# Logits of tile 20, second half, moved ahead of the accumulation of tile 18 in TensorE's order (vision tower with soft mixture of experts)

## The chip, the cores and the metric

One Trainium2 chip, one of its cores. The metric is the device time of one execution in microseconds (us), lower is better.

## The reference, cut to what matters

```python
h = tokens(x)                                   # 64 images x 37 tokens = 2368 tokens of 256
h = layernorm(h + gated_attention(h))           # 8 heads, no softmax
# soft mixture of experts, 64 experts x 32 slots = 2048 slots
logits  = (einsum('tzd,ed->tze', h, phi_w) + phi_b).reshape(t, z, 64, 32)
D       = softmax(logits, axis=3)               # over the 32 slots of an expert
C       = softmax(logits, axis=2)               # over the 64 experts
X_tilde = clip(einsum('tznp,tzd->npd', D, h))   # dispatch: sums over all tokens
X_tilde = tanh(layernorm(X_tilde))
Y_tilde = einsum('npd,ndH->npH', X_tilde, expert_w) + expert_b
h = layernorm(h + einsum('tznp,npH->tzH', C, Y_tilde))
```

## The kernel before, in words

Every engine has an instruction stream of its own, written out by hand, and the streams meet only at semaphores. The first 400 us or so make the tokens and the attention; they are not touched. Then comes the **dispatch stage**, on which the change lies, and after it the **combine stage**.

The dispatch stage goes twice over the 2368 tokens, which are TT = 19 tiles of 128: tiles n = 0 to 18 are the first pass (the first 1024 slots), n = 19 to 37 the second (the other 1024). In a pass, PSUM banks 4 to 7 gather the sum over its 19 tiles. The work of one tile n:

- `logits(n, i)`, i = 0 and 1 (TensorE, line 1446): two matmuls each, 512 slots per half. In the second pass tile n writes the banks n % 2 and n % 2 + 1, an odd tile its upper bank first. So bank 1 is shared by neighbours, and `logits(n, 1)` waits for semaphore `l_sub` to say that VectorE is done with tile n - 1; `logits(n, 0)` asks only for tile n - 2.
- `dispatch(n)` on VectorE: the maxima per expert of each half (`bank_maxima`, line 973, twice), the maxima per slot position (line 979), the two subtractions (lines 984 and 991; the end of 991 is `l_sub`), in the second pass two small ones (1014, 1015), then sums and reciprocals (997, 998). The sums wait for ScalarE's exponential (`m_exp`).
- `dispatch(n)` on ScalarE: the two exponentials (lines 680 and 684) and in the second pass a small one (691).
- `normalise(n)` on GpSimd (line 503): makes the dispatch weights, `m_dn`.
- `accumulate(n)` on TensorE (line 1458, 8 matmuls): adds the tile into banks 4 to 7. At the first and the last tile of a pass there is one more small matmul per bank (line 1456 opens the sums, line 1461 closes them).

After tile 18 ScalarE copies the four finished banks out (`take_slots`, line 698), and `accumulate(19)` may open each bank again only after its copy (`x_cp`). In ScalarE's stream these four copies stand between the exponentials of tile 19 and those of tile 20. From tile 20 on, VectorE also works on the statistics of the copied slots, four times (`slot_stats`, lines 1033 to 1046), and TensorE on the transposes and products of the first eight expert groups (lines 1470 and 1480). SyncE stores each tile's logits to DRAM and loads expert weights, each issue placed behind a tile of this stage. The combine stage (from about 663 us) reads the stored logits back (lines 1064 to 1084), turns them (1490) and multiplies them (1499).

TensorE's order around the seam of the passes is written out in two loops:

```python
            for n in range(TT):
                ...
                elif n + 2 > TT:
                    logits(TT + 1, 0)
                accumulate(n)
            for n in range(TT, HALF_TILES):
                if n + 1 < HALF_TILES:
                    logits(n + 1, 1)
                if n > TT:
                    accumulate(n - 1)
                if n + 2 < HALF_TILES:
                    logits(n + 2, 0)
```

so that it reads: logits(20, 0), accumulate(18), logits(20, 1), logits(21, 0), logits(21, 1), accumulate(19), logits(22, 0), logits(22, 1), accumulate(20), and so on.

Of the kernel before, what the change touches and what calls it, by code (L numbers as in the profile page):

```python
# [6 lines left out]
def vit_tower_kernel(nc, x, tok_w, tok_b, cls_token, pos_embed, gamma, w_qkv, b_qkv, w_a, b_a,  # L7
# [37 lines left out]
    TT = -(-TOK // NP)  # L45
# [8 lines left out]
    with ctx:  # L54
# [86 lines left out]
        def of_group(a, g):  # L141
            _, i, n = GROUPS[g]
            return a.rearrange("p b t -> p (b t)")[:, i * T:(i + n) * T]
# [118 lines left out]
        HALF_TILES = 2 * TT  # L262
# [6 lines left out]
        def need(eng, semaphore, value):  # L269

            if value > 0:
                eng.wait_ge(semaphore, value)
# [12 lines left out]
        def logit_bank(n):  # L285

            return 2 * (n % 2) if n < TT else n % 2

        def logit_order(n):
            return (0, 1) if n < TT or n % 2 == 0 else (1, 0)  # L290
# [975 lines left out]
        def _(pe):  # L1266
# [167 lines left out]
            def logits(n, i):  # L1434

                half, t = n // TT, n % TT
                s = logit_order(n)[i]
                if half == 0:
                    pe.wait_ge(h_cp, (1 if t == 0 else EARLY) if t < EARLY else TT)
                if n == 0:  # L1440
                    pe.wait_ge(v_ev, NG)
                need(pe, l_sub, n - 2 + 1 if half == 0 or i == 0 else n - 1 + 1)
                bank = PS[:, logit_bank(n) + s, :]
                cols = slice(half * HS + s * BANK, half * HS + (s + 1) * BANK)
                for k in range(KD):
                    ins = t_.matmul(bank, h1T[:, t, k], phiT[:, k, cols], start=k == 0, stop=k == KD - 1)  # L1446
                ins.then_inc(m_lg, 1)

            def accumulate(n):
                half, t = n // TT, n % TT  # L1450
                pe.wait_ge(m_dn, n + 1)
                for b in range(4):
                    if t == 0:
                        if half:
                            pe.wait_ge(x_cp, b + 1)
                        t_.matmul(PS[:, 4 + b, :], zeros3[0:1], bias3[0:1, 0:BANK], start=True, stop=False)
                    for j in (2 * b, 2 * b + 1):
                        ins = t_.matmul(PS[:, 4 + b, (j % 2) * D:(j % 2 + 1) * D], dn[n % 2][:, j * NP:(j + 1) * NP],  # L1458
                                        h1[:, t, :], start=False, stop=False, skip_group_check=True)
                    if t == TT - 1:  # L1460
                        ins = t_.matmul(PS[:, 4 + b, :], zeros3[0:1], bias3[0:1, 0:BANK], start=False, stop=True)
                        if b < 3:
                            ins.then_inc(x_acc, 1)
                ins.then_inc(m_x, 1)

            def transpose_slots(j, bank):
                pe.wait_ge(e_th, j + 1)
                need(pe, e_tc, j - 1)
                for k in range(KD):
                    ins = t_.transpose(PS[:, bank, k * NP:(k + 1) * NP], xs[:, j, k * NP:(k + 1) * NP], ident)  # L1470
                ins.then_inc(e_tr, 1)

            def experts(j, bank, at=0):
                pe.wait_ge(e_tc, j + 1)
                pe.wait_ge(d_we[j % WEB], 32 * (j // WEB + 1))
                need(pe, e_cp, j - 1)
                for k in range(KD):
                    for e in range(EC):
                        rows = slice(e * SL, (e + 1) * SL)
                        ins = t_.matmul(PS[rows, bank, at:at + D], xtT[j % 2][:, k, rows], we[j % WEB][k][:, e], start=k == 0,  # L1480
                                        stop=k == KD - 1, skip_group_check=True)
                ins.then_inc(e_mm, 1)
# [97 lines left out]
            for n in range(TT):  # L1580
                if 0 < n and n + 2 < TT:
                    for i in range(2):
                        logits(n + 2, i)
                elif n + 2 == TT:
                    for i in range(2):
                        logits(TT, i)
                elif n + 2 > TT:
                    logits(TT + 1, 0)
                accumulate(n)
            for n in range(TT, HALF_TILES):  # L1590
                if n + 1 < HALF_TILES:
                    logits(n + 1, 1)
                if n > TT:
                    accumulate(n - 1)
                if n + 2 < HALF_TILES:
                    logits(n + 2, 0)
                if n in EXPERT_TILE:
                    j = EXPERT_TILE.index(n)
                    need(pe, e_cp, j)
                    transpose_slots(j, 3)  # L1600
                if n - 1 in EXPERT_TILE:
                    experts(EXPERT_TILE.index(n - 1), 3, D)
# [46 lines left out]
```

## Time and profile before

| | us |
|---|---|
| median of 3 runs | 855.84 |
| lowest and highest of them | 855.74, 856.72 |
| the profiled execution, its own time | 856.47 |
| its span, first to last instruction | 854.8 |
| TensorE (matmul) busy | 816.5 |
| VectorE busy | 698.6 |
| ScalarE busy | 347.0 |
| GpSimd busy | 225.9 |

The profiled execution is one execution of its own, beside the three runs. A row of the time line merges neighbouring instructions of one line: start, duration to the end of the last, engine, line, and in brackets how long the engine stood idle before it and which instruction released it. PE is TensorE, DVE VectorE, ACT ScalarE, POOL GpSimd. A TensorE row counts each fp32 matmul as two records, so one `logits(n, i)` is "x4" and one `accumulate(n)` has "x16" of line 1458. The end of a merged row is modelled and runs past the start of the next; the pitch from start to start is what one piece of work takes.

### The profile page before, as it was taken

How to read it: one execution, taken by the hardware profiler on the slowest of the kernel's cores; microseconds unless marked ns; L12 is line 12 of the kernel's file. 1: busy time of each engine (PE TensorE's matmuls, PEld its weight loads, DVE VectorE, ACT ScalarE, POOL GpSimd, SP SyncE). 2: the span in 40 equal slices, each digit the busy share in tenths (PEclk: the TensorE clock that was granted, in tenths of full speed). 3: DMA queues.
4: the chain of work that ended last, by engine and by line, in shares of the span. 5: the costliest groups of instructions: out<-in, count | busy, mean ns of one | idle time of the engine just before them, and what ended most of it. 6: DMA issues, size and time to landing. Idle time of an engine off the chain costs nothing. (4 is left out here: it accounts for less than half of the span.)

```text
span 854.8 us, 11293 instructions
## 1 busy us (share of the span) xinstructions
PE 816.5 (96%) x4170; PEld 576.6 (67%) x4170; DVE 698.6 (82%) x1160; ACT 347.0 (41%) x530; POOL 225.9 (26%) x181
## 2 busy tenths in 40 slices
PE   6999989999999999989999998999989899999997
PEld 5887666566566667846666664655656488888886
DVE  1438989989999995478999978999998699989982
ACT  2468786845852322362222233333232422222221
POOL 4320000011002111122222222322315356556562
PEclk9999999999999999999999999999999999999999
DMA  6610020000000120325354621352526633433400
GB/s 195 173 57 1 1 99 1 1 12 6 3 12 12 35 91 17 102 70 188 132 173 132 151 85 50 114 181 99 173 102 218 229 124 120 158 111 119 158 13 23
DMA packets 46205, 79.93 MB, mean 94 GB/s; under 512 B 6329, under 2 KB 34503, under 8 KB 46151
## 3 DMA queue, kind: packets, MB, share of 16 engines
q1 hardware_dynamic: 46151, 79.21, 27.9%
q8 instruction: 34, 0.56, 0.3%
q14 instruction: 20, 0.16, 0.1%
HBM read 54.43 MB, written 24.77 MB: 93 GB/s over the span
## 5 line engine op out<-in xcount | busy, mean ns | idle before, releaser
L1446 PE MATMUL PS<-arena 128*128 128x512 f32 x304 | 142.2, 602 | 7.5 <-DVE arena L991 6.8
L1458 PE MATMUL PS<-arena 128*128 128x256 f32 x608 | 141.2, 382 | 0.0
L1499 PE MATMUL PS<-arena 128*128 128x256 f32 x608 | 137.7, 379 | 0.0
L1458 PEld LDWEIGHTS PS<-arena 128*128 128x128 f32 x608 | 114.1, 190 | 34.2 <-issue 20.4
L503 POOL TENSOR_TENSOR arena<-arena 128x1024 f32<-128x1024 f32 x38 | 72.4, 1906 | 206.9 <-DVE arena L998 206.9
L1499 PEld LDWEIGHTS PS<-arena 128*128 128x128 f32 x608 | 112.4, 190 | 14.7
L680 ACT ACTIVATE arena<-arena 128x1024 f32<-128x1024 f32 x38 | 40.2, 1057 | 168.3 <-DVE arena L984 168.3
L1446 PEld LDWEIGHTS PS<-arena 128*128 128x128 f32 x304 | 56.1, 190 | 61.1 <-issue 48.3
L714 ACT ACTIVATE arena<-PS 128x512 f32<-128x512 f32 x76 | 41.3, 595 | 131.0 <-PE PS L1490 131.0
L517 POOL TENSOR_TENSOR arena<-arena 128x1024 f32<-128x1024 f32 x38 | 90.4, 2401 | 11.1 <-DVE arena L1084 11.1
L477 POOL TENSOR_TENSOR arena<-arena 111x1 f32<-111x1 f32 (+1 forms) x22 | 15.7, 715 | 286.2 <-DVE arena L952 286.2
L1355 PE MATMUL PS<-arena 128*128 128x324 f32 (+3 forms) x256 | 73.5, 431 | 4.5 <-DVE arena L915 4.5
L1338 PE MATMUL PS<-arena 128*128 128x324 f32 (+3 forms) x256 | 69.2, 417 | 1.3 <-ACT arena L602 1.3
L973 DVE TENSOR_REDUCE arena<-PS 128x16 f32<-128x512 f32 x76 | 49.9, 668 | 23.3 <-PE PS L1446 23.1
L1077 DVE TENSOR_REDUCE arena<-arena 128x64 f32<-128x2048 f32 x17 | 63.8, 3754 | 0.9 <-DMA arena<-lg_scratch 0.9
L874 DVE TENSOR_TENSOR arena<-arena 128x288 f32<-128x288 f32 (+1 forms) x144 | 60.7, 421 | 4.1 <-ACT arena L637 1.1
L1355 PEld LDWEIGHTS PS<-arena 128*128 128x128 f32 x256 | 44.9, 193 | 26.1 <-DVE arena L915 7.5
L1338 PEld LDWEIGHTS PS<-arena 128*128 128x128 f32 x256 | 47.2, 195 | 19.6 <-ACT arena L602 3.2
L915 DVE SCALAR_TENSOR_TENSOR arena<-PS,arena 128x342 f32<-128x342 f32 (+3 forms) x64 | 45.9, 736 | 6.9 <-PE PS L1355 4.2
L1255 DVE TENSOR_SCALAR arena<-arena 128x256 f32<-128x256 f32 x19 | 40.4, 2128 | 13.5 <-POOL arena L521 13.5
L1308 PE MATMUL PS<-arena 128*128 128x324 f32 (+1 forms) x192 | 50.5, 413 | 0.6 <-ACT arena L555 0.6
L991 DVE TENSOR_TENSOR arena<-PS,arena 128x1024 f32<-128x1024 f32 x38 | 46.5, 1223 | 1.3
(138 smaller groups left out, 1238.9 us busy)
## 6 DMA issues: line engine op xcount, KB each, us to landing
lg_scratch<-arena SPq DMA_DIRECT2D x38, 512.0 KB, 3.0
arena<-lg_scratch SPq DMA_DIRECT2D x19, 1024.0 KB, 5.2
arena<-in_L_ffn_expert_w_dram SPq DMA_DIRECT2D x32, 512.0 KB, 5.3
arena<-in_x_dram SPq DMA_DIRECT2D x9, 648.0 KB
h_scratch<-arena SPq DMA_DIRECT2D x21, 111.0 KB
out_dram<-arena SPq DMA_DIRECT2D x18, 128.0 KB, 1.8
arena<-in_L_ffn_phi_w_dram SPq DMA_DIRECT2D x1, 2048.0 KB, 9.7
arena<-in_L_ffn_expert_b_dram SPq DMA_DIRECT2D x4, 512.0 KB, 6.6
```

What stands on the lines that cost most here:

```text
L503: g_.tensor_tensor(dn[n % 2].rearrange("p (n s) -> p n s", s=SL), dl[n % 3].rearrange("p (n s) -> p n s", s=SL), ssum[n % 2].unsqueeze(2). ...
L517: g_.tensor_tensor(part, part, weight[t % 2][:, h].unsqueeze(1).to_broadcast([NP, HE, SL]), ALU.mult).then_inc(f_cn, 1)
L874: v.tensor_tensor(four, last, by, ALU.mult).then_inc(sc_step, 1)
L973: v.tensor_reduce(smx[:, s * part:(s + 1) * part], lg_of(n)[:, s * part:(s + 1) * part], AX.X, ALU.max).then_inc(m_max, 1)
L991: v.tensor_tensor(lgs[n % 2].rearrange("p (n s) -> p n s", s=SL), lg_of(n), mxn[:, half, t].unsqueeze(1).to_broadcast([NP, HE, SL]), ALU.s ...
L1077: v.tensor_reduce(part_sum[par], lc[t % LB].rearrange("p (h n s) -> p h s n", h=2, s=SL), AX.X, ALU.add).then_inc(f_sum, 1)
L1308: ins = t_.matmul(PS[:, 4 + j % 2, 0:n], tokWT[:, kc, e * NP:(e + 1) * NP], patchT(q)[:, kc, half * PH:(half + 1) * PH, :].rearrange("p w ...
L1338: ins = t_.matmul(PS[:, u % 2, 0:(t1 - t0) * b], wa[:, k, c * 2 * NP + p:(c + 1) * 2 * NP:2], half_of(q, k, h), start=k == 0, stop=k == KD ...
L1355: ins = t_.matmul(PS[:, 2 + u % 2, 0:(t1 - t0) * b], wqkv[:, k, at:at + NP], half_of(q, k, h), start=k == 0, stop=k == KD - 1)
L1446: ins = t_.matmul(bank, h1T[:, t, k], phiT[:, k, cols], start=k == 0, stop=k == KD - 1)
L1458: ins = t_.matmul(PS[:, 4 + b, (j % 2) * D:(j % 2 + 1) * D], dn[n % 2][:, j * NP:(j + 1) * NP], h1[:, t, :], start=False, stop=False, skip ...
L1499: ins = t_.matmul(PS[:, 6 + t % 2, 0:D], ct[t % 2][:, s], yt[:, s], start=s == 0, stop=s == SC - 1)
```

## The change

```diff
@@ -1586,9 +1586,10 @@
                         logits(TT, i)
                 elif n + 2 > TT:
                     logits(TT + 1, 0)
+                    logits(TT + 1, 1)
                 accumulate(n)
             for n in range(TT, HALF_TILES):
-                if n + 1 < HALF_TILES:
+                if TT < n < HALF_TILES - 1:
                     logits(n + 1, 1)
                 if n > TT:
                     accumulate(n - 1)
```

The added call runs at n = 18 alone, so logits(20, 1) now stands ahead of accumulate(18), the last tile of the first pass; the second loop leaves out its call for n = 19 in exchange. No instruction is added or removed, and the streams of VectorE, ScalarE, GpSimd and SyncE are what they were.

TensorE at the seam of the passes, before. L1446 is logits, two rows to a half: the rows shown first are logits(20, 0); L1458 and L1461 are accumulate(18); the six rows of L1446 behind it are logits(20, 1), (21, 0) and (21, 1); L1456 opens accumulate(19).

```order
789 L1446 MATMUL PS<-arena 128x512 [waits l_sub]
790 L1446 MATMUL PS<-arena 128x512
791 L1458 MATMUL PS<-arena 128x256 [waits m_dn]
...
799 L1461 MATMUL PS<-arena 128x512
800 L1446 MATMUL PS<-arena 128x512 [waits l_sub]
801 L1446 MATMUL PS<-arena 128x512
802 L1446 MATMUL PS<-arena 128x512 [waits l_sub]
803 L1446 MATMUL PS<-arena 128x512
804 L1446 MATMUL PS<-arena 128x512 [waits l_sub]
805 L1446 MATMUL PS<-arena 128x512
806 L1456 MATMUL PS<-arena 128x512 [waits x_cp,m_dn]
```

And now:

```order
789 L1446 MATMUL PS<-arena 128x512 [waits l_sub]
790 L1446 MATMUL PS<-arena 128x512
791 L1446 MATMUL PS<-arena 128x512 [waits l_sub]
792 L1446 MATMUL PS<-arena 128x512
793 L1458 MATMUL PS<-arena 128x256 [waits m_dn]
...
801 L1461 MATMUL PS<-arena 128x512
802 L1446 MATMUL PS<-arena 128x512 [waits l_sub]
803 L1446 MATMUL PS<-arena 128x512
804 L1446 MATMUL PS<-arena 128x512 [waits l_sub]
805 L1446 MATMUL PS<-arena 128x512
806 L1456 MATMUL PS<-arena 128x512 [waits x_cp,m_dn]
```

One pair of matmuls with its wait for VectorE's tile 19 has gone from behind the accumulation to ahead of it; the order of the others is kept.

ScalarE at the same place, the same in both: the exponentials of tile 19, the four copies of the finished sums, the exponentials of tile 20.

```order
289 L680 ACTIVATE arena<-arena 128x1024 [waits m_sub]
290 L684 ACTIVATE arena<-arena 128x1024 [waits l_sub]
291 L691 ACTIVATE arena<-arena 128x2x32 [waits f_cs]
292 L698 ACTIVATE arena<-PS 128x512 [waits x_acc] x3
293 L698 ACTIVATE arena<-PS 128x512 [waits m_x]
294 L680 ACTIVATE arena<-arena 128x1024 [waits m_sub]
295 L684 ACTIVATE arena<-arena 128x1024 [waits l_sub]
```

Nothing moved here, but the last copy (row 293) waits for the end of accumulate(18), and the exponential of tile 20 (row 294) is queued behind it.

## Rows read from the trace of the kernel before

**Rows 1.** The page's part 1, busy time of the engines.

```profile
PE 816.5 (96%) x4170; PEld 576.6 (67%) x4170; DVE 698.6 (82%) x1160; ACT 347.0 (41%) x530; POOL 225.9 (26%) x181
```

**Rows 2.** Waits of TensorE and VectorE, 500 to 663 us: total, times, longest.

```profile
PE PS L1446 <- DVE arena L991: 6.8, 3, 2.8
...
DVE arena L973 <- PE PS L1446: 10.5, 8, 5.7
```

**Rows 3.** Time line of TensorE across the seam of the passes.

```profile
505.70 1.88 PE L1446 MATMUL PS<-arena 128*128 128x512 f32 x4
507.42 1.02 PE L1458 MATMUL PS<-arena 128*128 128x256 f32 x4
...
512.51 0.39 PE L1461 MATMUL PS<-arena 1*128 1x512 bf16 x1
512.83 3.70 PE L1446 MATMUL PS<-arena 128*128 128x512 f32 x8
519.11 1.99 PE L1446 MATMUL PS<-arena 128*128 128x512 f32 x4 [2.58 <-DVE arena L991]
521.03 0.39 PE L1456 MATMUL PS<-arena 1*128 1x512 bf16 x1
...
526.46 3.60 PE L1446 MATMUL PS<-arena 128*128 128x512 f32 x8
```

**Rows 4.** Time line of VectorE, tiles 19 to 21, and its next wait.

```profile
505.43 1.22 DVE L991 TENSOR_TENSOR arena<-PS,arena 128x1024 f32<-128x1024 f32 x1
...
508.57 0.63 DVE L973 TENSOR_REDUCE arena<-PS 128x16 f32<-128x512 f32 x1
514.85 0.69 DVE L973 TENSOR_REDUCE arena<-PS 128x16 f32<-128x512 f32 x1 [5.65 <-PE PS L1446]
...
517.83 1.22 DVE L991 TENSOR_TENSOR arena<-PS,arena 128x1024 f32<-128x1024 f32 x1
...
519.46 1.22 DVE L997 TENSOR_REDUCE arena<-arena 128x32 f32<-128x1024 f32 x1
...
526.61 1.22 DVE L991 TENSOR_TENSOR arena<-PS,arena 128x1024 f32<-128x1024 f32 x1
...
545.30 0.69 DVE L973 TENSOR_REDUCE arena<-PS 128x16 f32<-128x512 f32 x1 [0.80 <-PE PS L1446]
```

**Rows 5.** Time lines of ScalarE and of GpSimd at the seam.

```profile
512.93 0.60 ACT L698 ACTIVATE arena<-PS 128x512 f32<-128x512 f32 x1 [0.78 <-PE PS L1461]
517.83 1.06 ACT L680 ACTIVATE arena<-arena 128x1024 f32<-128x1024 f32 x1 [4.30 <-DVE arena L984]
...
508.73 1.90 POOL L503 TENSOR_TENSOR arena<-arena 128x1024 f32<-128x1024 f32 x1 [5.49 <-DVE arena L998]
```

**Rows 6.** Time line of TensorE, its two later waits in the dispatch stage.

```profile
597.70 1.99 PE L1446 MATMUL PS<-arena 128*128 128x512 f32 x4 [1.42 <-DVE arena L991]
...
623.90 3.57 PE L1446 MATMUL PS<-arena 128*128 128x512 f32 x4 [2.82 <-DVE arena L991]
```

**Rows 7.** By stretch: length, busy time of PE, PEld, DVE, ACT, POOL, granted clock, DMA share, GB/s.

```profile
519.00:520.00 1.00, 0.89 (x2) 0.49 (x3) 0.93 (x4) 0.91 (x1) 0.00 (x0) 1.00 0.00 0
...
624.00:626.00 2.00, 2.00 (x3) 0.87 (x4) 1.93 (x6) 1.18 (x3) 0.07 (x1) 0.54 0.12 47
626.00:628.00 2.00, 2.00 (x5) 1.01 (x4) 1.29 (x3) 1.00 (x2) 1.82 (x1) 0.61 0.53 215
```

**Rows 8.** The chain of waits that ended last, from the dispatch into the combine stage.

```profile
623.90 3.57 PE PS L1446 x4
627.47 3.57 PE PS L1458 x16
...
634.69 3.46 PE PS L1458 x16
...
669.38 1.04 PE PS L1480 x16
...
671.40 10.90 DMA arena<-lg_scratch
```

## The prediction

> **What bounds the kernel now.** I read the shares of busy time first: TensorE 816.5 us, 96% of the span, VectorE 698.6, 82% [rows 1]. That is an average, so I asked next, for the dispatch stage alone, who waits for whom. From 500 to 663 us TensorE waits only three times for VectorE, 6.8 us in all, and VectorE eight times for TensorE, 10.5 us in all, of which one wait is 5.7 us [rows 2]. The stage is thus close to TensorE's own length, with two engines that take turns at ending a wait. Then I read the time lines at the place of the change.
>
> TensorE runs logits(20, 0) at 505.70 and accumulate(18) from 507.42 to 512.83, logits(20, 1) and logits(21, 0) from there, and then stands idle for 2.58 us until logits(21, 1) may start at 519.11 [rows 3]. It waits for line 991 of VectorE, the last reader of tile 20, which starts at 517.83 and lasts 1.22 us [rows 4]. Why is VectorE late with tile 20? It had taken the first half's maxima at 508.57 and then waited 5.65 us, until 514.85, for the second half, logits(20, 1) [rows 4], which TensorE started 2.02 us earlier, at 512.83 [rows 3]. So the two idle times are one loop: VectorE waits for a logits half that stands behind an accumulation, and TensorE then waits for what VectorE makes of it. After this place TensorE goes on without a wait up to 596.3, that is, to the wait of 1.42 us ahead of 597.70 [rows 6].
>
> **Logits(20, 1), moved forward.** A half of the logits takes 1.72 us of TensorE (505.70 to 507.42) and accumulate(18) 5.41 us (507.42 to 512.83) [rows 3]. The moved call may start once line 991 of tile 19 has ended: 505.43 + 1.22 = 506.65 [rows 4], 0.77 us ahead of 507.42. I therefore cost its new wait at nothing, with a cover of 0.77 us. It runs 507.42 to 509.14, and its result reaches VectorE 2.02 us after its start, at 509.44 and not 514.85: 5.41 us earlier. VectorE's idle time there shrinks from 5.65 to 0.24 us.
>
> **Accumulate(18), moved back by 1.72 us.** It runs 509.14 to 514.55. Its input was ready long before: GpSimd's step for tile 18 had ended at 508.73 - 5.49 = 503.24, where its idle time ahead of tile 19 begins [rows 5]. Who waits for its end? ScalarE. The last of its four copies started at 512.93, 0.42 us after the last closing matmul at 512.51 [rows 3, 5]; now it starts at 514.65. The exponential of tile 20 is queued behind it, and this is **what becomes late next**: VectorE would have handed over its subtraction at 517.83 - 5.41 = 512.42, but ScalarE starts on it only at 514.65 + 0.60 = 515.25 and is done after 1.06 us, at 516.31 [rows 5]. VectorE's sums (line 997), before at 519.46 [rows 4] and by the shift alone at 514.05, then start at about 516.35. So of VectorE's 5.41 us some 2.3 are given back to a wait for ScalarE, and 3.1 us are left.
>
> **Logits(21, 0), (21, 1) and accumulate(19).** TensorE starts logits(21, 0) at 514.55 and could start logits(21, 1) at 516.27. What that one waits for, line 991 of tile 20, doesn't depend on ScalarE and ends at 519.05 - 5.41 = 513.64, 2.6 us before. There is no wait any more. Logits(21, 1) takes 516.27 to 517.99, and accumulate(19) starts at 517.99 and not at 521.03: **3.04 us earlier**. Its gates are open: the fourth copy is done at 514.65 + 0.60 = 515.25, GpSimd's tile 19 at 508.73 + 1.90 = 510.63 [rows 5]. The 3.04 us are more than the 2.58 us of idle time because the modelled end of a row (512.83 + 3.70) runs 0.26 us past the pitch of 2 x 1.72, and the first half after the wait takes 1.92 us, not 1.72 [rows 3]. I take 3.04, since it compares starts; the bound below is 2.58, the idle time alone, and above it can't be more here, for TensorE then works without a gap.
>
> **Does the gain live?** TensorE is 3.04 us early from accumulate(19) on, VectorE 3.1. The next place at which they meet is logits(22, 1), which TensorE would reach at 526.46 + 1.72 = 528.18, against line 991 of tile 21 ending at 527.83 [rows 3, 4]: a margin of 0.35 us before and about 0.4 after. At 545.30 VectorE waits 0.80 us for TensorE [rows 4], so from there it is tied to TensorE's gain of 3.04. The two later waits of TensorE, 1.42 and 2.82 us [rows 6], are differences between the two engines; with both shifted alike they stay what they are and are neither won nor paid. Loads and stores are each issued behind a tile and shift with it. The chain that ended last runs from there through TensorE's logits and accumulations and the expert products at 669.38 to a load of 10.90 us for the combine stage [rows 8]. That load starts behind TensorE's work, so the combine stage moves as a whole.
>
> Sum: minus 3.04 us. From the profiled execution's own 856.47 that gives 853.43. The median of the runs, 855.84, lies 0.63 below that execution, and from it I get 855.84 - 3.04 = **852.8**.
>
> **The clock.** TensorE was granted full speed behind the 2.58 us wait (1.00 from 519 to 520), but after the 2.82 us wait 0.54 and 0.61 from 624 to 628, the lower level of 1.2 GHz for most of it [rows 6, 7]. Two rows of the chain there last 3.57 and 3.57 us where 1.92 and 3.46 are usual [rows 3, 8]: 7.14 - 5.38 = 1.76 us. The change takes away the shorter wait, which cost no clock, and keeps the longer, in another position in time. The spread of the three runs, 0.98 us, may be this fall present or absent. I leave it as it is in the sum and count its coming or going as a case. The Trainium skill ("TensorE: Matmul & The Clock Gate", Part 1, "What's actually happening") says that the chip's activity window runs free of the kernel, so that one kernel has a varying number of slow matmuls from run to run. By that rule the fall at 624 is a matter of phase and the sum could be 1.76 us better, or carry the fall in executions that had none; one trace can't show which.
>
> **The rivals.**
> - *The clock falls otherwise than in most runs before.* For it: a wait of 2.58 us kept the clock and one of 2.82 us lost it, so the case is near an edge. If the median run has the fall now and loses it, 852.8 - 1.76 = 851.0; if it has none now and gets one, by the spread of the runs 852.8 + 0.98 = 853.8. Chance 0.12.
> - *ScalarE's queue takes the gain.* The delayed exponential leaves VectorE 3.1 us against TensorE's 3.04, with 0.35 us of margin at logits(22, 1). If the copies or the exponential come 1 us later than worked out, VectorE's gain is 2.1, TensorE waits there for 0.6 us, and the time is 853.4; if all is absorbed later, at the waits of 597.70 and 623.90, it is 855.8. Against it: VectorE waits for TensorE at 545.30, so it has 0.80 us to spare by then. Chance 0.09, two thirds of it within 0.2% of before.
> - *A wait ahead of the accumulation.* This is the one on the other side. The moved logits wait for line 991 of tile 19, and accumulate(18), the four copies, tile 20's exponentials and all of tile 21 are queued behind that wait. It costs nothing while that line ends by 507.42; it eats the gain when the line ends 0.77 + 3.04 = 3.81 us later than in the trace. Were it late by 5.65 us, as long as VectorE's longest wait of the stage [rows 4], the loss would be 5.65 - 3.81 = 1.84 us: 857.7. Against it: that line runs without a wait in the trace, and nothing ahead of it is changed. Chance 0.04.
> - *Nothing happens.* That the two places were already equal in time can't be squared with the 5.65 us wait; the order shows that the call moved. Chance 0.01, 855.8.
>
> **How the numbers follow.** The forecast as worked out has the remaining 0.74, with a range of its own of 852.0 to 853.6: the bound of 2.58 gives 853.3, and the median of a few runs moves by some tenths. The range down to 851.2 takes in most of the clock case, and up to 854.1 the dear clock case and the first part of ScalarE's. A measurement of this kernel can tell about 0.2%, 1.7 us, from no change, so faster means under 854.1: 0.74 + 0.12 + 0.03 = 0.89. Within: 0.06 + 0.01 = 0.07. Slower, over 857.5: 0.04.
>
> **What would show each step.** In the changed profile VectorE's second maximum of tile 20 starts near 509.4 with 0.2 us of idle time, not 5.65; ScalarE's last copy starts near 514.65 and tile 20's exponential right behind it; VectorE has a new wait of about 2.3 us ahead of line 997, released by ScalarE's line 680; TensorE has no wait at logits(21, 1), and accumulate(19) starts near 518.0. The waits of 1.42 and 2.82 us are still there, 3 us earlier, and the load of 10.90 us starts near 668.4. The prediction is wrong if TensorE waits at 507.42, if a new wait stands at logits(22, 1), or if either later wait grows.

## The result, and the profile after

The changed kernel is faster. Over 15 executions each the median went from 858.43 us (855.45 to 860.98) to 854.21 us (852.29 to 855.32); the ratio is 0.9949 with a 95% interval of 0.9935 to 0.9963, a gain of 3.2 to 5.6 us. The forecast, 852.8 us in a range of 851.2 to 854.1, rested on a median of 855.84 from three runs, 2.6 us under the one of fifteen. So the absolute time lies 0.1 us above the range, while the measured ratio, put on the forecast's own base, gives 0.9949 x 855.84 = 851.5 us (850.3 to 852.7), near its lower end. The base was luck of the draw: the three runs are all under 858 us, and 8 of the fifteen are over it. The gain that the forecast gave, 3.04 us, is 0.36%; what was measured is 0.51%, so a part of it is not in my sum.

TensorE at the seam of the passes, time line of the changed kernel:

```profile
507.68 3.60 PE L1446 MATMUL PS<-arena 128*128 128x512 f32 x8
511.11 1.03 PE L1458 MATMUL PS<-arena 128*128 128x256 f32 x4
...
516.21 0.38 PE L1461 MATMUL PS<-arena 1*128 1x512 bf16 x1
516.52 3.70 PE L1446 MATMUL PS<-arena 128*128 128x512 f32 x8
520.16 0.38 PE L1456 MATMUL PS<-arena 1*128 1x512 bf16 x1
```

The wait of 2.58 us of [rows 3] is gone: both halves of tile 20 run at 507.68, accumulate(18) behind them, then both of tile 21, then accumulate(19). From the start of logits(20, 0) to that of accumulate(19) it was 521.03 - 505.70 = 15.33 us; it is 520.16 - 507.68 = 12.48. **The path gained 2.85 us.** The absolute times are later than before by 1.98 us at 507.68. This execution had a slow clock in its first microseconds, 0.72, 0.50 and 0.88 where the one before had 1.00, but it was only 0.46 us late at the first logits (363.73 against 363.27). Most of the rest came with another fall of the clock at 374, 0.75 from 375 to 380 where the one before had 1.00: the eight logits records at 373.89 take 5.40 us there and 3.70 before (stretches: length, busy times, granted clock, DMA share and GB/s):

```profile
10.00:15.00 5.00, 2.56 (x25) 2.01 (x23) 1.44 (x5) 1.28 (x4) 3.13 (x4) 0.72 0.57 185
15.00:20.00 5.00, 3.88 (x19) 3.73 (x20) 1.22 (x4) 1.20 (x3) 2.70 (x4) 0.50 0.57 232
20.00:30.00 10.00, 10.00 (x67) 9.76 (x66) 1.91 (x5) 2.48 (x7) 3.91 (x5) 0.88 0.82 234
375.00:380.00 5.00, 5.00 (x15) 2.42 (x15) 2.76 (x5) 1.18 (x3) 1.90 (x1) 0.75 0.60 220
```

```profile
373.89 5.40 PE L1446 MATMUL PS<-arena 128*128 128x512 f32 x8 [0.71 <-ACT arena L676]
```

VectorE and ScalarE at the same place, time lines of the changed kernel:

```profile
510.55 1.45 DVE L973 TENSOR_REDUCE arena<-PS 128x16 f32<-128x512 f32 x2
...
518.20 1.22 DVE L997 TENSOR_REDUCE arena<-arena 128x32 f32<-128x1024 f32 x1 [2.19 <-ACT arena L680]
```

```profile
516.63 0.60 ACT L698 ACTIVATE arena<-PS 128x512 f32<-128x512 f32 x1 [0.78 <-PE PS L1461]
517.12 1.05 ACT L680 ACTIVATE arena<-arena 128x1024 f32<-128x1024 f32 x1
```

VectorE's 5.65 us between the two maxima of tile 20 [rows 4] have shrunk to nothing that shows in the merged row, and 2.19 us of it have come back ahead of the sums, released by the exponential that stands right behind the fourth copy. The waits from 500 to 663 us, total, times and longest:

```profile
DVE arena L973 <- PE PS L1446: 5.2, 8, 0.8
...
DVE arena L997 <- ACT arena L680: 2.2, 1, 2.2
```

VectorE's waits for TensorE went from 10.5 us [rows 2] to 5.2. The later waits of TensorE are what they were, and so is the fall of the clock behind the second:

```profile
596.82 1.99 PE L1446 MATMUL PS<-arena 128*128 128x512 f32 x4 [1.41 <-DVE arena L991]
598.64 3.62 PE L1458 MATMUL PS<-arena 128*128 128x256 f32 x16
602.10 1.88 PE L1446 MATMUL PS<-arena 128*128 128x512 f32 x4
...
623.00 3.59 PE L1446 MATMUL PS<-arena 128*128 128x512 f32 x4 [2.81 <-DVE arena L991]
626.38 3.76 PE L1458 MATMUL PS<-arena 128*128 128x256 f32 x16
629.98 1.88 PE L1446 MATMUL PS<-arena 128*128 128x512 f32 x4
```

So 2.85 of some 4.2 us are explained. Of the rest, two places were suspects: the load at the start of the combine stage, in the chain of waits 10.90 us before [rows 8] and here shorter,

```profile
662.37 1.09 PE L1490 MATMUL PS<-arena 128*128 128x128 f32 x8
...
671.51 8.41 DMA arena<-lg_scratch
```

and the clock, of which each trace shows one execution only. From the first line 1490 of the combine stage to the end it is 854.8 - 663.3 = 191.5 us before and 852.5 - 662.4 = 190.1 here. The spans of the two traces differ by 2.3 us: 2.85 won at the seam and 1.4 in the combine stage, less the 1.98 by which this execution was late.

### The profile page after: what moved, and what is told of

The parts are those of the page before. It is cut to its first block and busy times, and to the rows that moved or that the text cites. A ratio compares the mean times of both kernels' runs of the same rounds, so it can differ in the third digit from the quotient of the medians.

```text
span 852.5 us, 11293 instructions
## 1 busy us (share of the span) xinstructions
PE 817.0 (96%) x4170; PEld 576.8 (68%) x4170; DVE 697.5 (82%) x1160; ACT 346.6 (41%) x530; POOL 225.6 (26%) x181
## 5 line engine op out<-in xcount | busy, mean ns | idle before, releaser
L1446 PE MATMUL PS<-arena 128*128 128x512 f32 x304 | 143.7, 607 | 4.9 <-DVE arena L991 4.2
L1458 PE MATMUL PS<-arena 128*128 128x256 f32 x608 | 141.1, 381 | 0.0
L1458 PEld LDWEIGHTS PS<-arena 128*128 128x128 f32 x608 | 113.9, 189 | 34.5 <-issue 20.2
L1446 PEld LDWEIGHTS PS<-arena 128*128 128x128 f32 x304 | 56.7, 192 | 59.3 <-issue 50.2
L997 DVE TENSOR_REDUCE arena<-arena 128x32 f32<-128x1024 f32 x38 | 46.1, 1212 | 2.6 <-ACT arena L680 2.6
```

The lines of the kernel that those rows point to most:

```text
L997: link(dve, v.tensor_reduce(ssum[n % 2], ex_of(n), AX.X, ALU.add), m_sum, n + 1)
```

## The experiments

Each ratio compares with the kernel before on the same chip. Besides ratios I use means over executions, since those of the kernel before turned out to fall into two groups, under and over 858 us; each mean says over how many. These means pool executions of several chips, so they carry the differences between chips: on its four chips the kernel before has means of 857.76 (47 executions), 858.20 (19), 858.10 (11) and 857.23 (17).

**The kernel before against itself.** No edit.

> The kernel before, unchanged, against itself. Every theory: ratio 1.000. It shows how far one profile of this kernel is from another. Seam theory (in part of the executions of the kernel before, the wait of 2.58 us at the seam also loses the clock, which the change takes away with the wait): among the profiles of kernels that keep this wait, some show a granted clock near 0.5 for about 3.4 us behind it, at 1.5 to 1.8 us each. Load theory (the extra gain beyond 2.85 us is the load of the combine stage, 10.90 us in one profile and 8.41 in the other, by chance): no fall at the seam, but the load's length differs by 1 us or more between two profiles of this one kernel.

Ratio 1.0006, interval 0.9989 to 1.0024, median 856.91 of 12 against 857.37 of 35. Its trace has full clock behind the seam's wait (the half takes 520.88 - 518.96 = 1.92 us), and its load takes 8.82 us where the first trace of the same kernel had 10.90.

**The wait filled.** TensorE gets two dummy matmuls, and the order stays that of before:

```diff
             for n in range(TT, HALF_TILES):
+                if n == TT + 1:
+                    for r in range(2):
+                        pe.wait_ge(x_cp, 4)
+                        t_.matmul(PS[:, 4, :], h1T[:, 0, 0], phiT[:, 0, 0:BANK], start=True, stop=True)
                 if n + 1 < HALF_TILES:
```

> The kernel before with two dummy logits matmuls (1.7 us of TensorE, results thrown away, bank 4, behind its copy) in the wait of 2.58 us ahead of logits(21, 1); the order is that of before. Path theory alone: nothing is gained or lost, since the dummies end 0.8 us before the wait does: ratio 0.999 to 1.001. Seam theory: the clock can't fall there any more, and this kernel gains what the change gained beyond its 2.85 us, about 1.3 us on average: ratio near 0.9985. Load theory: 1.000 within its interval.

Ratio 0.9983, interval 0.9963 to 1.0002: near what the seam theory said, but 1 is still inside. TensorE's time line shows that nothing on the path moved (523.08 + 1.92 - 509.67 = 15.33 us for the seam, as before), with 0.87 us of idle time left:

```profile
509.67 1.88 PE L1446 MATMUL PS<-arena 128*128 128x512 f32 x4
...
520.33 1.88 PE L1594 MATMUL PS<-arena 128*128 128x512 f32 x4
523.08 1.99 PE L1446 MATMUL PS<-arena 128*128 128x512 f32 x4 [0.87 <-DVE arena L991]
```

The profiled execution took 859.33 us, with no fall at the seam. It was 3.51 us late already at the first logits (366.78 against 363.27 in the first trace of the kernel before), with a granted clock of 1.00 in both up to 100 us. So an execution can be long for a reason ahead of this stage, too.

**Half of the wait filled.** The same with `range(1)`.

> The kernel before with one dummy matmul pair (0.86 us) at the start of the wait of 2.58 us: 1.7 us of idle time are left. Seam theory: a wait of 1.42 us near 597 never lost the clock in the traces so far, so this one won't either, and the kernel does as well as the one with two dummies: mean 1.0 to 1.5 us under the kernel before, hardly an execution over 858.5 us. Load theory: as the kernel before, 0.9990 to 1.0010.

Ratio 0.9981, interval 0.9966 to 0.9996, so under 1. The two fillings together, 24 executions, have a mean of 856.45 us; the kernel before, in all 94 executions of the experiments, 857.80: 1.35 us less (95% interval 0.8 to 1.9), with no edit that takes anything off the path. On the same chip it is 1.31 us for the first filling (12 against 47) and 1.76 for the second (12 against 19). Over 858 us were 3 of the 24 and 42 of the 94. Useless work in an idle time makes this kernel faster. The record has the mean granted clock of every execution, and it parts the two groups: all 42 over 858 us have 0.992 or less, 47 of the other 52 have 0.993 or more. A clock of 0.986 or less is found in 20 of the 94, in none of the 24 filled and in none of 21 of the changed kernel. My expectation that hardly one of the filled kernels would pass 858.5 us held for this one (none of 12), and not quite for the other (two of 12).

**The exponential first.** The changed kernel, with ScalarE's exponential of tile 20 ahead of the fourth copy:

```diff
             for n in range(2, HALF_TILES):
-                dispatch(n)
+                dispatch(n, n == TT + 1)
                 for b in range(4):
                     if n == TT:
+                        if b == 3:
+                            slot_exp(TT + 1)
                         take_slots(b)
```

(`dispatch` leaves its own call of `slot_exp` out where the flag is set.)

> The changed kernel with the exponential of tile 20 moved ahead of the last of the four copies in ScalarE's order. It takes away the 2.19 us for which VectorE waited for it. Path theory: TensorE sets the pace from the seam to the wait near 596, so VectorE's 2 us are lost again at its next waits for TensorE: the same time as the changed kernel, 0.3 to 0.5% under the kernel before. Rival (ScalarE's queue took part of the gain): 1 to 2 us faster than the changed kernel.

Ratio 0.9955 (0.9939 to 0.9971), mean 853.76 over 12, against 853.71 for the changed kernel over 21 (the 15 of the result and the 6 of the experiment further down). VectorE's wait for ScalarE went from 2.2 to 0.8 us (this kernel's lines stand three further down from here on, L1000 is the sums),

```profile
DVE arena L1000 <- ACT arena L680: 0.8, 1, 0.8
```

and the time didn't move: the rival wanted 1 to 2 us less. From accumulate(19) to TensorE's next wait for VectorE it is 595.85 - 519.20 = 76.65 us here and 596.82 - 520.16 = 76.66 in the changed kernel's trace. The 1.4 us of VectorE's wait that this takes away cost nothing.

**The call in the middle.** Accumulate(18) in two halves, logits(20, 1) between them (`accumulate` takes the list of its four PSUM banks, here two and two):

```diff
+                if n == TT - 1:
+                    accumulate(n, range(0, 2))
                     logits(TT + 1, 1)
-                accumulate(n)
+                    accumulate(n, range(2, 4))
+                else:
+                    accumulate(n)
```

> The changed kernel with logits(20, 1) in the middle of accumulate(18) and not ahead of it: its result comes 2.7 us earlier than before in place of 5.4. Path theory: line 991 of tile 20 then ends at 519.05 - 2.7 = 516.35 in the times of the first profile, 0.1 us behind TensorE's arrival at 516.27: the wait of 2.58 us is down to about 0.1 to 0.3, and the time is that of the changed kernel to 0.3 us. VectorE's wait for ScalarE shrinks to under 1 us. Rival (the time follows how early VectorE gets tile 20, not TensorE's idle time): half of the gain is lost, 1.5 us slower than the changed kernel.

Ratio 0.9952 (0.9935 to 0.9968), mean 853.40 over 12. The seam takes 520.43 - 507.85 = 12.58 us, 0.10 more than in the changed kernel:

```profile
507.85 1.88 PE L1446 MATMUL PS<-arena 128*128 128x512 f32 x4
...
512.22 1.99 PE L1446 MATMUL PS<-arena 128*128 128x512 f32 x4
516.70 3.80 PE L1446 MATMUL PS<-arena 128*128 128x512 f32 x8
520.43 0.38 PE L1456 MATMUL PS<-arena 1*128 1x512 bf16 x1
```

VectorE's longest wait for TensorE is 2.9 us here in place of 5.7, and its wait for ScalarE is gone. Half of the advance is enough, because the gain is TensorE's idle time and not how early VectorE gets its tile.

**Two more traces of the kernel before.**

> The kernel before, unchanged, one profiled execution. Seam theory: of the 47 executions of this kernel in the first comparison 20 took over 858.5 us, most of them at a mean clock of 0.992 or less, while of 24 executions of the two variants without a wait at the seam none did. If this execution is one of the slow kind, its trace shows the granted clock near 0.5 right behind the 2.58 us wait, and TensorE reaches logits(22, 0) 1.7 us or more later than 20.8 us after the start of logits(20, 0). Load theory: no fall there in any trace; the slow kind shows a longer load at 670 us.

855.74 us, full clock at the seam (1.00 from 520 to 525), 15.34 us for it, a load of 9.81 us.

> The same as the run ahead of it, once more, since each theory speaks of part of the executions: under the seam theory about 4 in 10 traces show the fall.

860.76 us, and this is one of those over 858. TensorE's time line at the seam:

```profile
508.29 1.88 PE L1446 MATMUL PS<-arena 128*128 128x512 f32 x4
...
521.72 3.62 PE L1446 MATMUL PS<-arena 128*128 128x512 f32 x4 [2.59 <-DVE arena L991]
525.26 0.39 PE L1456 MATMUL PS<-arena 1*128 1x512 bf16 x1
```

After the same wait of 2.6 us the half takes 525.26 - 521.72 = 3.54 us and not 1.92, and the stretch behind the wait has a granted clock of 0.66:

```profile
520.00:525.00 5.00, 3.29 (x4) 1.18 (x4) 4.79 (x12) 2.26 (x3) 1.25 (x1) 0.66 0.26 103
```

The seam takes 525.26 - 508.29 = 16.97 us, 1.64 more than in the three other traces of this kernel, and VectorE passes it on with a wait of 1.03 us for TensorE two tiles later. Its load took 8.74 us, less than in the shorter executions, so the load theory falls: the load's length varies from 8.74 to 10.90 us over four traces of the kernel before and is 8.41 and 10.10 in two of the changed one. The later fall, too, is dearer in this trace:

```profile
628.10 3.78 PE L1446 MATMUL PS<-arena 128*128 128x512 f32 x4 [2.81 <-DVE arena L991]
631.68 4.90 PE L1458 MATMUL PS<-arena 128*128 128x256 f32 x16
636.42 1.88 PE L1446 MATMUL PS<-arena 128*128 128x512 f32 x4
```

8.32 us from the wait to the next logits, against 629.98 - 623.00 = 6.98 in the changed kernel's trace and 602.10 - 596.82 = 5.28 at full clock, behind its wait of 1.41 us.

The 5.02 us between this execution and the 855.74 of the other trace are not all made at the seam. It was 1.29 us late at the first logits (364.35 against 363.06), 0.98 more came up to logits(20, 0), with a fall of the clock on the way,

```profile
375.00:380.00 5.00, 5.00 (x11) 2.12 (x10) 2.33 (x5) 1.34 (x2) 1.90 (x1) 0.67 0.70 247
```

where the other has 1.00, then 1.63 at the seam and 1.45 behind the later wait (8.32 against 631.10 - 624.23 = 6.87); the combine stage gave 0.3 back.

**The wait made longer.** The kernel before, with one reduction of VectorE done twice:

```diff
                 dve.wait_ge(m_lg, 2 * n + 2)
+                if n == TT + 1:
+                    v.tensor_reduce(cmx[:, TT - 1], lg_of(n).rearrange("p n s -> p s n"), AX.X, ALU.max)
                 v.tensor_reduce(mxn[:, half, t], ...
```

> The kernel before with one VectorE reduction of tile 20 done twice (1.13 us from start to start, the extra result is thrown away): TensorE's wait at the seam grows from 2.58 to 3.7 us. So far this wait was followed by a fall of the clock in one of four traces of the kernel before (price 1.62 us), the wait of 2.82 us in all ten traces that have it, waits of 2.28 us or less in none. Seam theory: the fall now comes in every execution, so the fast kind of execution (mean 856.3 in 41 of 77) is gone: lowest time 856.3 - 1.5 + 1.1 + 1.6 = 857.5, mean 859 or more, against 856.3 + 1.1 = 857.4 for the fast kind by the added work alone. Open, and told apart by the trace: whether a fall at the seam makes the later one (behind 2.82 us) dearer, as in the one trace that has both, 2.9 us in place of 1.5. Rival (the slow kind of execution has nothing to do with the seam): 4 or 5 in 10 executions stay within 1.1 us of the fast kind, lowest about 855.9, mean 857.9 + 1.1 = 859.0 with the same two kinds.

Ratio 1.0027 (1.0010 to 1.0044), mean 859.53 over 12 against 857.23 over 17: 2.3 us for 1.13 us of added work, and the lowest execution at 857.60 where 856.1 would be the lowest of before plus the work. The means fit what I expected, but weakly: the 2.3 us have an interval of 1.1 to 3.5, so the added work alone is only just outside, and 7 of 12 executions lie over 858 + 1.13 us against 6 of 17 over 858. And the trace contradicts me:

```profile
520.65 1.99 PE L1448 MATMUL PS<-arena 128*128 128x512 f32 x4 [3.71 <-DVE arena L993]
522.57 0.38 PE L1458 MATMUL PS<-arena 1*128 1x512 bf16 x1
...
625.42 3.78 PE L1448 MATMUL PS<-arena 128*128 128x512 f32 x4 [2.83 <-DVE arena L993]
629.00 4.88 PE L1460 MATMUL PS<-arena 128*128 128x256 f32 x16
633.71 1.88 PE L1448 MATMUL PS<-arena 128*128 128x512 f32 x4
```

After a wait of 3.71 us the first half took its usual 1.92 us, at full clock. Thus a longer wait at the seam is no certain fall. And the later one took 8.29 us, as dear as in the trace of 860.76 us, with no fall at the seam, so this dearer fall needs none there. From the wait to the next logits it is 8.29 and 8.32 us in 2 of the 5 traces that have the seam's wait whole, and 6.77 to 6.98 in the other 3 and in the 6 without that wait or with it filled that still have the later one; so few can be chance.

**The late waits filled, with useful work.** The changed kernel, with parts of the accumulation that stands behind a late wait taken ahead of it:

```diff
             for n in range(TT, HALF_TILES):
+                k = {30: 1, 33: 3, 34: 3, 35: 1, 36: 1}.get(n, 0)
+                if k:
+                    accumulate(n - 1, range(k))
                 if TT < n < HALF_TILES - 1:
                     logits(n + 1, 1)
                 if n > TT:
-                    accumulate(n - 1)
+                    accumulate(n - 1, range(k, 4))
```

> The changed kernel with parts of the waiting accumulation taken ahead of logits(n + 1, 1) in the later tiles: one of four parts of accumulate(29), three of accumulate(32) and (33), one of (34) and (35). TensorE then works through its two later waits of 1.42 and 2.82 us. Clock part: the fall behind the 2.82 us wait (1.76 us) is gone. VectorE's own work sets the pace there, so of the 4.2 us of TensorE's idle time only what VectorE waited for is won, 0.7 + 0.5 + 0.8 us, and part of what TensorE does behind VectorE's last tile. Expected 1.5 to 3 us faster than the changed kernel, ratio to the kernel before 0.992 to 0.994. Rival (VectorE alone is the bound up to the combine stage): under 0.5 us better than the changed kernel.

Ratio 0.9907, interval 0.9885 to 0.9929; median 850.34 us (850.07 to 853.10, 6 executions). TensorE's waits from 480 to 663 us:

```profile
PE PS L1458 <- POOL arena L503: 1.2, 1, 1.2
...
PE PS L1446 <- DVE arena L991: 0.7, 2, 0.5
```

4.2 us of waits for VectorE have become 0.7, there is no fall of the clock in the dispatch stage, and a new wait of 1.2 us for GpSimd's last tile stands at the end, where accumulate(37) now comes as soon as its weights do. This is faster than both kernels, and its ratio is better than the 0.992 to 0.994 that I expected. Right behind the stage, though, a fall has come that the changed kernel's trace doesn't have (its clock is 1.00 from 660 to 670):

```profile
660.86 1.07 PE L1471 MATMUL PS<-arena 128*128 128x128 f32 x4 [1.22 <-issue]
```

```profile
660.00:665.00 5.00, 4.06 (x30) 1.67 (x34) 1.17 (x6) 3.38 (x8) 0.69 (x1) 0.66 0.03 3
```

All 14 traces have this wait of 1.2 us; the clock falls behind it in this one and in the other late version's (0.66 there too). From the first line 1491 to the end this trace takes 848.5 - 657.1 = 191.4 us, the changed kernel's two 190.1 and 190.7, so part of what the filling won may be paid back there; a combine stage of 191.5 us without a fall, in the first trace of before, leaves that open.

**Only one of them.** The same with `{33: 3}`.

> The changed kernel with three of the four parts of accumulate(32) taken ahead of logits(34, 1), and nothing else: only the 2.82 us wait is filled. Clock part: the fall behind it (1.76 us and more) can't come there. But TensorE then stands before logits(35, 1), where VectorE isn't ready, so most of the 2.6 us of work turns up as a new wait about 7 us later, and the fall may come there in its place. If the clock is the price: mean 0.5 to 1.5 us under the changed kernel. If only idle time counts: 0 to 0.5 us.

Ratio 0.9932 (0.9910 to 0.9953), mean 852.58 over 6. The filled wait turns up again one tile later, shorter:

```profile
618.93 2.86 PE L1458 MATMUL PS<-arena 128*128 128x256 f32 x12
621.84 1.99 PE L1446 MATMUL PS<-arena 128*128 128x512 f32 x4
...
628.90 1.99 PE L1446 MATMUL PS<-arena 128*128 128x512 f32 x4 [2.28 <-DVE arena L991]
630.72 3.62 PE L1458 MATMUL PS<-arena 128*128 128x256 f32 x16
```

No fall follows the 2.28 us. The mean is 1.1 us under that of the changed kernel over 21, and 0.7 under its 853.29 over 6 on the same chip; both lie within what "the clock is the price" gave, though six executions don't settle it against 0.5.

**The changed kernel again.**

> The changed kernel, unchanged, for a comparison on one chip. Path plus seam theory: mean 3.5 to 4.3 us under the kernel before, ratio 0.995 to 0.996; no execution over 857. In its trace no wait and no fall at the seam.

Ratio 0.9940 (0.9921 to 0.9960), mean 853.29 over 6, the longest 854.60. No wait at the seam.

**The late waits and the exponential.** The late version with `{30: 2, 33: 3, 34: 3, 35: 2, 36: 2}` and the exponential first.

> The late waits filled a little further (two parts of accumulate(29), three of (32) and (33), two of (34) and (35)) and the exponential of tile 20 ahead of the last copy. Since TensorE sets the pace from the seam to 594 us, the exponential gives nothing; the other parts at most 0.5 us: 850.0 to 850.8, ratio 0.990 to 0.992. Rival: logits halves that start later now make VectorE wait, 0.5 us worse than the variant with one part each.

Ratio 0.9914 (0.9895 to 0.9932), mean 850.94 over 6 against 850.80 for the other table: the same. The two late versions together have 12 executions with a mean of 850.87, 2.8 us under the changed kernel's 853.71 over 21; this one is 2.35 under the changed kernel on its own chip.

## Why the prediction was right, point by point

**The moved call** held in every number that was its own: no wait for line 991 of tile 19, both halves back to back, VectorE's idle time gone. **What becomes late next** was named and came: 2.19 us ahead of line 997, where I had worked out 2.3. That it costs nothing was argued from VectorE's later wait for TensorE; cutting it to 0.8 us changed nothing, so it is shown for that part.

**The path** gave 2.85 us for my 3.04. The 0.19 us are two small terms. I put the whole of "1.92 us, not 1.72" down to the wait. But a half behind a wait that is followed by fp32 work takes 598.64 - 596.82 = 1.82 us, so the wait has 0.10 of it, and the other 0.10 belongs to the small bf16 matmul of line 1456 that follows; it is still there. And I priced logits(21, 0) and (21, 1) behind accumulate(18) at 2 x 1.72 = 3.44, while eight records behind the closing bf16 matmul of line 1461 run 0.10 longer than eight behind fp32 work (3.70 against 3.60, at 516.52 and 507.68). Together they take 520.16 - 516.52 = 3.64 us.

**"The gain lives"** held: the later waits stayed at 1.41 and 2.81 us. The kernels with the seam's wait merely filled have a mean of 856.45, the changed one 853.71: 2.74 us between them (2.1 to 3.4) are what the new order gives on the path, against 2.85 in the traces. The load, though, did not start near 668.4 but at 671.51: 1.98 us of that are this execution's late start, and 1.0 lies between line 1490 and the load (8.13 us before, 9.14 here), a distance of 8.1 to 9.1 us in the twelve traces without a fall of the clock at that place.

**The clock** is the term that was mis-sized, and it makes about a third of the measured gain. The ratio fell into the range because that was wide enough, not because the sum had this term. The step was "the shorter wait, which cost no clock"; it stood in the sum as nothing, read from one trace. Over executions the idle time of the seam costs 1.35 us on average (94 executions against 24). The two differences, 1.35 and 2.74, add up to the 4.09 us between 857.80 and 853.71 by the way they are formed; what supports the split is that the second agrees with the traces. That the idle time is the cause is shown by the fillings. How it costs that much isn't settled. The one trace in four with a fall at the seam pays 1.64 us there and 1.34 more than the changed kernel's behind the later wait, 3.0 in all. If that were the price of each execution over 858 us (42 of 94, less the 3 of 24 that the fillings leave), it would be 1.0 us on average: an estimate from one trace. The rest, and whether the dear later fall hangs on the seam's wait at all, stay open; the lengthened wait has the dear one with full clock at the seam, but its times don't decide. My case for the clock was in the list of rivals, but only for the fall at 624, whose coming or going I had priced; that fall came in all 11 traces that have its wait, so the spread of the three runs was not its presence or absence. From start to start the wait's half and the accumulation take 630.87 - 623.90 = 6.97 us in the trace of before, and 602.99 - 597.70 = 5.29 at full clock: a price of 1.68 us, a little less than my 1.76, which mixed lengths of rows with pitches.

**ScalarE's queue** and **the wait ahead of the accumulation**, the rival with the other sign, did not occur in any of the seven traces with the new order or half of it; the cover of 0.77 us was not touched. Whether a delay of VectorE would turn the change into a loss wasn't tried.

## What to carry to other kernels

When two engines each wait once at the same seam, look for the piece of work whose result opens the loop and stands behind one that nobody waits for; the gain is the idle time of the engine that sets the pace, 2.85 us here, and not the 5.65 us of the other. In this kernel an idle time of TensorE of 2.6 us was worth filling even with work that nobody needs. Parts of an accumulation that is ready do it better: the late version got another 2.8 us like that, at waits where TensorE's idle time was also on the path. Price a change of a third of a percent from more than one trace: the spread between executions of one kernel, 7.5 us over 94 of them, was larger than the effect.

## What the runs showed of the hardware that I had not expected

The same wait of 2.58 or 2.59 us in the same kernel was followed by full clock in three traces and by the lower level of 1.2 GHz in one; one wait of 3.71 us was followed by full clock, and 11 of 11 waits of 2.81 to 2.83 us at another place by the lower level. Shorter waits were followed by it as well: one of 0.71 or 0.72 us at 374 in 3 of 14 traces, and the one of 1.22 us at the start of the combine stage in 2 of 14, against what I had written ahead of the lengthened wait, that waits of 2.28 us or less never were. So the length of a wait alone does not decide. The Trainium skill ("TensorE: Matmul & The Clock Gate", Part 1, "What's actually happening") says that the chip's activity window runs free of the kernel, so that the same code meets it at another point each time; the three traces against one agree. What it doesn't explain is why one place falls always: there the wait comes behind 1.0 us of expert products (line 1480, 32 columns of the array at a time), at the seam behind full logits. I did not try that place with other work ahead of it, so this difference is an observation and no cause.
